# A decoder kernel with retrieved experts: the gather of the products turned round, products as weights and row one-hots as moving data

**Profiler page.** One profiled execution on the slowest core, in us unless ns is written; L12 is line 12 of the kernel. 1 busy time (PEld: TensorE's weight loads), 2 busy tenths in 40 slices (PEclk: granted clock), 3 DMA queues, 4 the chain that ended last, 5 costly groups with the idle time before them and its releaser, 6 DMA issues.

```text
span 501.6 us, 10258 instructions
## 1 busy us (share of the span) xinstructions
PE 389.3 (78%) x4108; PEld 330.2 (66%) x4108; DVE 341.0 (68%) x1065; ACT 205.4 (41%) x356; POOL 33.6 (7%) x40
## 2 busy tenths in 40 slices
PE   3403983955799879974899879987998599995986
PEld 2302762645597758864787767886886478994865
DVE  0295246979748997749738988889369982878501
ACT  1332433770223668650223678531224475401830
POOL 7041000012100000012100000030000000000000
PEclk9655795865579989985579999975689899855989
DMA  8601000061100000450100000450000004500000
GB/s 258 259 0 42 1 1 1 1 276 64 43 1 1 3 2 2 171 192 3 44 2 0 3 3 0 171 190 1 0 1 3 2 2 170 184 8 1 3 1 21
DMA packets 9731, 26.72 MB, mean 53 GB/s; under 512 B 2896, under 2 KB 6480, under 8 KB 7376
## 3 DMA queue, kind: packets, MB, share of 16 engines
q1 hardware_dynamic: 8624, 24.44, 13.1%
q0 software_dynamic: 480, 1.57, 1.0%
q10 hardware_dynamic: 576, 0.01, 0.1%
HBM read 24.83 MB, written 1.18 MB: 52 GB/s over the span
## 4 chain that ended last, share of the span: by engine, by line
PE 53%; DVE 28%; issue 7%; ACT 7%; DMA 3%; DVEq 0%; SPq 0%; ACTq 0%
PE bank L1060 49%; DVE sidx L768 3%; DVE scr L744 3%; DVE wcol L900 2%; PE bank L1155 2%; DVE zsel L873 2%; PE bank L1219 2%; DVE oh_row L839 2%; DVE sval L763 2%; ACT oh_row L535 1%; DMA oh_row<-a_scratch 1%; DMA wa<-attn_WT 1%; DVE bb L737 1%; DVE y L694 1%; ACT sq L438 1%
## 5 line engine op out<-in xcount | busy, mean ns | idle before, releaser
L1060 PE MATMUL bank<-Z,oh_row 128*128 128x32 bf16 x1536 | 91.3, 234 | 18.4 <-DVE zsel L873 12.3
L1060 PEld LDWEIGHTS bank<-Z,oh_row 128*128 128x128 bf16 x1536 | 89.8, 121 | 21.4 <-issue 16.2
L504 ACT CAST Z<-bank 128x512 bf16<-128x512 f32 x96 | 50.5, 596 | 30.7 <-PE bank L1060 26.3
L1060 PE MATMUL bank<-ue,oh_row 128*128 128x256 f32 x256 | 61.2, 387 | 1.1 <-ACT oh_row L535 1.1
L1060 PEld LDWEIGHTS bank<-ue,oh_row 128*128 128x128 f32 x256 | 49.7, 195 | 10.5 <-ACT oh_row L535 1.3
L873 DVE TENSOR_TENSOR zsel<-bank,oh_col 64x256 f32<-64x256 f32 x64 | 37.1, 580 | 19.6 <-PE bank L1060 18.5
L1060 PE MATMUL bank<-aa,wup 128*128 128x256 f32 x128 | 42.5, 506 | 0.9 <-DVE aa L681 0.9
L1060 PE MATMUL bank<-y,mean_w 128*128 128x256 f32 x32 | 14.5, 600 | 36.8 <-DVE y L747 24.8
L1060 PEld LDWEIGHTS bank<-aa,wup 128*128 128x128 f32 x128 | 33.3, 266 | 8.4 <-issue 1.6
L472 ACT ACTIVATE scr<-bank,bup_half 128x256 f32<-128x256 f32 x32 | 15.2, 475 | 55.0 <-PE bank L1060 55.0
L535 ACT COPY oh_row<-bank 128x512 f32<-128x512 f32 x32 | 36.3, 1135 | 2.5 <-PE bank L1219 2.5
(11 more groups left out here) (144 smaller groups left out, 597.5 us busy)
## 6 DMA issues: line engine op xcount, KB each, us to landing
oh_row<-a_scratch SPq DMA_DIRECT2D x16, 1024.0 KB, 6.4
ue<-up_embed SPq DMA_DIRECT2D x1, 2048.0 KB, 9.8
wup<-W_upT SPq DMA_DIRECT2D x1, 1024.0 KB, 8.4
deT<-down_embed_T SPq DMA_DIRECT2D x1, 1024.0 KB, 5.9
out<-ob SPq DMA_DIRECT2D x4, 256.0 KB, 5.7
xT<-xT_in POOLq DMA_DIRECT2D x3, 256.0 KB, 3.3
vT<-ctxT_in POOLq DMA_DIRECT2D x3, 256.0 KB, 3.6
wa<-attn_WT SPq DMA_DIRECT2D x1, 512.0 KB, 6.1
```

The costliest lines, as they stand in the source:

```text
L504: nc.scalar.copy(Z3[:, part, 2 * n:2 * n + 2, :].rearrange("p b t -> p (b t)"), ps_ring[n % 4][:, :]).then_inc(s_zpart[part], 1)
L1060: return nc.tensor.matmul(out_, lhsT, rhs, start=start, stop=stop)
```

**Old kernel.**

- time, median of three runs: 504.58 us
- the profiled execution: time, span: 503.28 us, 501.6 us
- PE (TensorE matmul) busy: 389.3 us (78%)
- DVE (VectorE) busy: 341.0 us (68%)
- ACT (ScalarE) busy: 205.4 us (41%)
- mean granted TensorE clock: 0.798
- chain that ended last: PE 53%, DVE 28%, issue 7%, ACT 7%, DMA 3%

**Computes.**

```python
h = silu(x @ W_up.T + b_up) @ W_down.T + b_down              # 128 features per token
sim = q(h) against keys; scores, idx = top_k(sim, 8)         # 8 heads, two halves
indices = the 8 best of the 64 sums of each head             # 64 experts per token
z = einsum('btd,bthkd->bthk', h, down_embed[indices])        # gather: 64 products per token
z = silu(z * softmax(sc))
out = einsum('bthk,bthkd->btd', z, up_embed[indices])        # spread: weights back to 2048 experts
x = layernorm(x + out)
```

**Change tried.** Each product of the gather now has the 32 products of a pair as stationary and its 128 row one-hots as moving operand, and four pairs fill the four 32-column tiles of the array, so that a bank holds 4 x 128 outputs. VectorE selects with one operation per bank, by comparing a table of columns, broadcast through DRAM like the rows, with a column number per partition; the sum over the columns is four small float32 products per bank on TensorE. The gather gets six banks (one of them twice, two in turn) where it had two. A has a buffer of its own, and all four quarters of the row one-hots are made at the end of the round before. The layer norm's variance is spread over the partitions by its product, so that the step `inv` goes away; the square root's table is loaded ahead of the squares. The loop over rounds is written out.

```diff
             def rows(g):
                 ...
+                for j in range(TILES):
+                    sp.dma_start(b_scratch[bass.ds(g, 1), j].rearrange("o q s -> q (o s)"),
+                                 b16[j:P:TILES, :]).then_inc(s_bscr, 16)
                 ...
                 for n in range(NQ):
-                    if n == NQ // 2:
-
-                        sp.wait_ge(s_out, g * PAR + BASE)
                     ...
+                    if n == 1:
+                        sp.wait_ge(s_bscr, g * 16 * TILES + 16 * TILES)
+                        for j in range(TILES):
+                            tile_rows = slice(j * PAR * NB, (j + 1) * PAR * NB)
+                            sp.dma_start(b_at[tile_rows, :, :].rearrange("p q s -> p (q s)"), ...
+                                             [PAR * NB, T // TILES * P])).then_inc(s_bat, 16)
-            with sp.Fori(0, GROUPS - 2) as g:
-                one_round(g, g + 1, g + 2)
-            one_round(GROUPS - 2, GROUPS - 1, None)
+            for g in range(GROUPS - 1):
+                one_round(g, g + 1, g + 2 if g + 2 < GROUPS else None)
             ...
             # ScalarE
             def mean(g, n):
                 act.wait_ge(s_cen, g * 2 + n + 1)
+                nc.scalar.activation(warm[:, 0:1], eps[:, 0:1], ACT.Sqrt)
                 nc.scalar.activation(sq[:, :, :], (x1, x2)[n][:, :, :], ACT.Square).then_inc(s_sq, 1)
             ...
             # VectorE
             def gather(g, n):
                 dve.wait_ge(s_g, g * NBANK + n + 1 + BASE)
                 ...
-                for r, rows in enumerate(half_rows):
-                    last = nc.vector.tensor_tensor(
-                        zsel[rows, n % 2, :, :], ps[rows, :, r, :],
-                        oh_col[rows, :, n * BANKP:(n + 1) * BANKP].rearrange("p b t -> p t b"), ALU.mult)
-            def gather_sum(g, n):
-                dve.wait_ge(s_gused, g * NBANK + n + 1)
-                nc.vector.tensor_reduce(zs[:, n * BANKP:(n + 1) * BANKP], zsel[:, n % 2, :, :], AX_X, ...
+                nc.vector.scalar_tensor_tensor(
+                    zsel[:, 1 - n % 2, :, :], b_at[:, n * QUADS:(n + 1) * QUADS, :], col_id[:, 0:1],
+                    ps_gather[n][:, :].rearrange("p (q s) -> p q s", s=P), ALU.is_equal, ALU.mult).then_inc(s_gused, 1)
             ...
             def one_round(experts, mixers, ahead):
                 ...
                 mean(mixers, 1)
-                row(experts, 2)
-                row(experts, 3)
                 gather(experts, 3)
-                inv(mixers, 1)
                 ...
-                row(mixers, 0)
-                row(mixers, 1)
+                for n in range(NQ):
+                    row(mixers, n)
                 out_stats(experts, 0)
                 ...
             # TensorE
             def var(g, n):
                 pe.wait_ge(s_sq, g * 2 + n + 1)
-                for r in range(PAR):
-                    for k in range(KC):
-                        last = mm(ps_ln[:, GT + r:GT + r + 1], sq[:, k, r * T:(r + 1) * T], mean_w[:, 0:1], ...
-            def inv(g, n):
-                ...
+                for k in range(KC):
+                    last = mm(ps_ln[:, GT:2 * GT], mean_w[:, :], sq[:, k, :], k == 0, k == KC - 1)
             ...
             def gather(g, n):
-                for i in range(BANKP):
-                    t = n * BANKP + i
-                    o = ps_pair[n % 2][:, i * PAR * NB:(i + 1) * PAR * NB].rearrange("p (r b) -> p r b", r=PAR)
+                for q in range(QUADS):
                     for part in range(3):
-                        last = mm(o, oh_row[:, t, :], Z_of[part][:, t, :, :], part == 0, part == 2)
+                        for j in range(TILES):
+                            t = (n * QUADS + q) * TILES + j
+                            last = mm(ps_gather[n][j * PAR * NB:(j + 1) * PAR * NB, q * P:(q + 1) * P],
+                                      Z_of[part][:, :, t], oh_row[:, t, :], part == 0, part == 2)
+            def gather_sum(g, n):
+                ...
+                pe.wait_ge(s_gused, g * NBANK + n + 1)
+                for q in range(QUADS):
+                    t = (n * QUADS + q) * TILES
+                    last = mm(ps_zs[:, t:t + TILES], zsel[:, 1 - n % 2, q, :], tile_of[:, :], True, True)
             ...
             def one_round(experts, mixers, ahead):
-                for n in range(4):
-                    gather(experts, n)
+                gather(experts, 0)
+                gather(experts, 1)
+                gather(experts, 2)
+                gather_sum(experts, 0)
+                gather(experts, 3)
+                gather_sum(experts, 1)
+                gather(experts, 4)
+                gather(experts, 5)
                 mean(mixers, 1)
+                gather_sum(experts, 2)
+                gather(experts, 6)
                 var(mixers, 1)
-                gather(experts, 4)
-                inv(mixers, 1)
-                gather(experts, 5)
-                up(mixers, 0)
-                up(mixers, 1)
-                gather(experts, 6)
+                gather_sum(experts, 3)
                 gather(experts, 7)
-                up(mixers, 2)
-                up(mixers, 3)
+                for n in range(4, 8):
+                    gather_sum(experts, n)
+                for j in range(4):
+                    up(mixers, j)
```

More of the change, by code:

```diff
@@ L17, in decoder_kernel @@
 def decoder_kernel(nc, xT_in, ctxT_in, attn_WT, attn_b, time_decay, time_first, W_upT, b_up, W_downT, b_down,
-                   W_q, keys_T, down_embed_T, up_embed, out, a_scratch):
+                   W_q, keys_T, down_embed_T, up_embed, out, a_scratch, b_scratch):
     D, TOK = xT_in.shape
@@ L142, in decoder_kernel @@
         a16 = sb("a16", [P, NS], BF16)
+        b16 = sb("b16", [P, NS], BF16)
         esc = sb("esc", [P, PAR * HEADS, K8], F32)
@@ L163, in decoder_kernel @@
         neg_ident = sb("neg_ident", [P, P], BF16)
-        A = oh_row[:, T // 2:T, :].rearrange("p t s -> p (t s)").bitcast(F32).rearrange(
-            "p (b r t) -> p r b t", b=NB, r=PAR)
+        A_own = sb("A", [P, NB, PAR, T], F32)
+        A = A_own[:, :, :, :].rearrange("p b r t -> p r b t")
         AT = sb("AT", [P, 2, QUADS * P], F32)
-        zsel = sb("zsel", [P, 2, BANKP, NB], F32)
+        zsel = AT[:, :, :].rearrange("p n (q s) -> p n q s", s=P)
+        b_at = oh_rowT_own[:, 1].rearrange("p q a t -> p (q a t)").rearrange("p (q s) -> p q s", s=P)
+        lane = sb("lane", [P, 1], I32)
+        col_id = sb("col_id", [P, 1], F32)
+        tile_of = sb("tile_of", [P, TILES], F32)
         zs = sb("zs", [P, T], F32)
@@ L176, in decoder_kernel @@
         vo = sb("vo", [P, PAR], F32)
-        spare = sb("spare", [P, 32], F32)
-        ob = sb("ob", [P, PAR, D], F32)
-        Z_of = [Z3[:, part].rearrange("p b (r t) -> p t r b", r=PAR) for part in range(3)]
+        spare = sb("spare", [P, 64], F32)
+        ob = AT[:, 0, :].rearrange("p (r d) -> p r d", r=PAR)
+        Z_of = [Z3[:, part].rearrange("p b (r t) -> p (b r) t", r=PAR) for part in range(3)]
         bank = [ctx.enter_context(nc.psum_tensor(f"bank{i}", [P, 512], F32)) for i in range(8)]
@@ L186, in decoder_kernel @@
         ps_ln = bank[5]
+        ps_gather = ps_pair + ps_ring + ps_pair
+        ps_zs = bank[0][:, 0:T]
         ps_turn = bank[0]
@@ L245, in decoder_kernel @@
         s_ib = [sem(f"rows_broadcast_quarter{n}") for n in range(NQ)]
+        s_lane = sem("lane_in_tile_ready")
+        s_bscr = sem("cols_in_dram")
+        s_bat = sem("cols_broadcast")
         s_ohr = sem("onehot_row_ready")
@@ L359, in _ @@
                            allow_small_or_imprecise_dtypes=True)
+            nc.gpsimd.memset(tile_of[:, :], 1.0).then_inc(s_zeros, 1)
+            pool.wait_ge(s_zeros, 4)
+            nc.gpsimd.affine_select(out=tile_of[:, :], in_=tile_of[:, :], compare_op=ALU.is_ge, fill=0.0, base=0,
+                                    pattern=[[-PAR * NB, TILES]], channel_multiplier=1).then_inc(s_zeros, 1)
+            pool.wait_ge(s_zeros, 5)
+            nc.gpsimd.affine_select(out=tile_of[:, :], in_=tile_of[:, :], compare_op=ALU.is_ge, fill=0.0,
+                                    base=PAR * NB - 1, pattern=[[PAR * NB, TILES]], channel_multiplier=-1)
+            nc.gpsimd.iota(lane[:, :], [[0, 1]], base=0, channel_multiplier=1)
             nc.gpsimd.iota(row_id[:, :], [[0, 1]], base=0, channel_multiplier=1, allow_small_or_imprecise_dtypes=True)
@@ L399, in _ @@
             load(1)
-            with pool.Fori(0, GROUPS - 2) as g:
-                one_round(g, g + 1, g + 2)
-            one_round(GROUPS - 2, GROUPS - 1, None)
+            for g in range(GROUPS - 1):
+                one_round(g, g + 1, g + 2 if g + 2 < GROUPS else None)
         @block.scalar
@@ L528, in spread @@
                 act.wait_ge(s_a, g * NBANK + n + 1 + BASE)
+                if n == 0:
+                    act.wait_ge(s_store, g * 16 + DMA_BASE)
```

(90 more changed lines are left out.)

47 lines of the change are left out of this document (11 added, 36 removed).

**Effect.** New time over old: 1.068, so slower.

The kernel became slower: 537.5 us, the median of four runs (536.21 to 541.98), against 503.87 us before on the same chip; the ratio is 1.068, 95% interval 1.061 to 1.075. The profiled execution took 537.94 us with a span of 536.1 us, and the granted TensorE clock was 0.800 against 0.798. TensorE is busy 385.6 us (389.3 before) and VectorE 349.6 us (341.0): nearly the same work in 34.5 us more. VectorE is busy longer although the selection became shorter; the norms' new reciprocals of 256 elements (L691) alone take 15.5 us.

What follows compares the result with a forecast made beforehand. TensorE was taken to bound the stretch from layer norm to spread, VectorE those on both sides. From 504.6 us, 21 of gain, 17 of loss and 1 for less idle gave about 500; predicted 501, 80% range 490 to 513.

Steps and rivals of the forecast that it cites:

- the square root's table: On the layer norm's path: loading the table ahead of the squares was charged as 2 us of loss.
- loss at the turns between rounds: Before out_norm and the next scan: late lists and column table add 15 us, in the two rounds where idle doesn't hide them.
- the last turn and gather: After the last round: the last gather was to gain 2 us.
- the gain between the norm and the choice of experts: From layer norm to choice of experts: 6.5 us a round, about 19 us in three, more from VectorE than TensorE.
- TensorE's work in the gather: Eight banks fall from about 23 to 13 us a group; the new sums add up to 15 us; TensorE gains little.
- the lists' delay at the turn: Before VectorE's remaining work: lists three and four and column table, about 2.5 us a megabyte, delay out_norm 7.5 us.
- The 5.3 us in which VectorE had stood idle at the old loop's return: Round two: 5.31 us of issue idle at the loop's return was to hide most of the 7.5 us delay.
- The strongest way to slower: Written-out rounds wait for instructions as often as the loop; broadcasts delay all three rounds by 7 to 8 us: about 511 us.

**Why the prediction was wrong.**

The prediction was 501 us, from 490 to 513, and the kernel took 537.5 us against 503.87 before. It put 21 us of gain, 19 of them in the rounds proper, against 15 us of loss at the turns between rounds and 2 for the square root's table. The gain came out near its size. But the three turns, from VectorE's last write of the chosen experts' slots to the mean of the next round's norm, cost 42 us, and the last turn and gather, put at 2 us of gain, cost 13.6 us.

**The main cause** of the 33.6 us is two delays at the turn of the round, each shown by undoing it alone. VectorE makes the row one-hots of quarters three and four of the token pairs before its remaining work, and waits for their lists: with these two moved behind the second bank of the gather, and nothing else, the kernel took 512.4 us (25.1 us less). And the gather's products, as weights 256 bytes apart in a partition, hold up VectorE and ScalarE while they run: with the products 64 bytes apart, and nothing else, it took 520.3 us (17.2 less), at 272 bytes 520.9. With the order and the 64-byte layout together it took 494.1 us, 1.6% less than the kernel before.

**Right in size: the gain between the norm and the choice of experts.** Said to be 6.5 us a round, about 19 in three; measured from the norm's mean to the slots, 6.6, 6.4 and 3.9 us, 16.9 in all. It stayed in the kernel with both delays removed, 14.4 us. Part of it looks like luck, as it came from a place where the prediction had a cost. It charged 2 us for the square root's table on the norm's path. Before the change VectorE waited 3.7 and 3.2 us in two rounds for ScalarE's square root in the first norm of the group after; the first of these waits is

```profile
191.14 0.17 DVE L672 RECIPROCAL dev<-dev 128x2 f32<-128x2 f32 x1 [3.71 <-ACT dev L443]
```

In the changed kernel, which loads the table ahead, neither wait is left. The third round has no such norm, and there the gain was 3.9 us. No run undid this part of the change alone.

**Near in size: TensorE's work in the gather.** The prediction said that TensorE gains little; it had the eight banks of a gather at about 13 us instead of 23 and the sums at up to 15; measured over four gathers, 54.3 us instead of 91.3 for the products and 50.6 us for the sums, together 13.6 us more than before.

**The step that failed in size: the lists' delay at the turn.** The prediction charged the lists of quarters three and four and the column table as three megabytes at 2.5 us each, the time by which quarter two came behind quarter one: 7.5 us more before out_norm (the layer norm of the finished group) and the next scan. Measured, the last one-hots started 22.7 us after the slots at the second turn against 9.2 before, 13.5 us more, and 12.4 to 13.3 at the others. The rate of a quarter was taken over to a table that is loaded in another form, by four transfers to 32 partitions each. The profile of the changed kernel's transfers from 205 to 240 us (busy share of the DMA engines in tenths, and GB/s, in 40 slices) is

```profile
DMA  0002007599999989998999993100000000000270
GB/s 0 0 9 46 10 9 141 187 421 449 393 449 412 318 178 234 215 215 215 365 365 403 431 421 131 47 28 0 0 0 0 0 0 0 0 0 0 74 245 0
```

At first two quarters pass at 393 to 449 GB/s; then, for five slices, the table brings the rate to 178 to 234, with the engines as busy as before. With the table moved behind the quarters the kernel took 524.5 us, so its place is worth 13.0 us. A smaller part was put at nothing: the column list is written to DRAM by four small transfers ahead of the first list, whose one-hots came 1.2 to 1.9 us later after the slots than before. No run undid that alone.

The Trainium skill, page "SBUF — State Buffer", section "Door 1: The DMA port swizzle (why `[64,N]` ≈ `[32,N]`)", says that a transfer to 32 partitions reaches half of the 16 ports and so about half the rate, 189 GB/s measured for 1 MiB. The 178 to 234 GB/s above, of four such transfers of 256 KB, agree; no run here separates the ports from other reasons.

**The step that was missing: that an instruction may change its duration because of another engine's.** Every term of the sum took the old durations of the WKV instructions. In the changed kernel the product of the update factors took 3.19 us for 0.69, the first step of the quotient 2.85 for 0.69 and the reciprocal of 512 elements 4.77 for 3.35 in the second round: 6.1 us, all on the path to the next norm. With the products 64 bytes apart they took 0.68, 1.58 and 3.35 us there, so 5.2 of the 6.1 us hang on the layout, and this turn became 5.3 us shorter. The spread, from which the new form's price was read, has its weights 64 bytes apart and shows nothing of it. The 5.3 us in which VectorE had stood idle at the old loop's return did hide part of the second turn, as forecast: it lost 11.6 us, the other two 14.7 and 15.7.

**The last turn and gather** was put at 2 us of gain. It has the same wait: out_norm ended 29.2 us after the slots against 19.7, 9.5 us more. The gather behind it then ran at a granted clock of 0.50, the lower level of 1.2 GHz, all but its first bank. The stretch from the changed kernel (us, busy of PE, PEld, DVE, ACT, POOL with counts, clock, DMA share, GB/s):

```profile
466.00:491.00 25.00, 24.73 (x357) 23.51 (x352) 7.84 (x11) 0.00 (x0) 0.00 (x0) 0.50 0.01 3
```

At that clock a bank cost about 1.75 us of products and 1.87 us of sums, 3.6 together, against 2.8 in the old form (four banks in 11.14 us, also at 0.50). There the sums cost more than the turned gather saved. TensorE had stood idle for 10.2 us before the second bank, and the granted clock fell in that time (0.72 over it); but in the kernel before it fell too, from 1.00 before 434 us to 0.50 from 440 us, in the middle of a gather without such a pause. With the one-hots of quarters three and four moved back, out_norm again ended 19.7 us after the slots, the gather ran at 1.00, and the stretch took 46.8 us, as before the change (46.5).

**The strongest way to slower**, written-out rounds that wait for instructions and broadcasts that delay all turns by 7 to 8 us, ended at 511 us. Its second half was the right place at half its size; the first half did not show: the time in which an engine waited for nothing that the profile shows is 6% of the chain that ended last, against 7% before.

**What to carry to other kernels.**

When a price is read from another stage, compare the layout of the operands and not only the shape of the product: weights of the same count and type 256 bytes apart slowed the other engines, and eight unused elements per row ended it. A transfer's rate holds for its form; one that writes fewer partitions, or has a small outermost size, has to be priced from a row of its own kind. And before work is moved ahead in an engine's order, ask what it waits for: everything behind it inherits that wait.

**What the runs showed of the hardware.**

While TensorE ran the gather's products with 32-column weights 256 bytes apart, VectorE's and ScalarE's instructions on their own tiles were held up, some until the products ended. ScalarE's timeline in the changed kernel, beside 1.69 us of gather that began at 222.52, shows the same exponential of 1024 elements twice:

```profile
220.94 1.06 ACT L477 ACTIVATE scr<-scr 128x1024 f32<-128x1024 f32 x1
221.89 2.38 ACT L479 ACTIVATE scr<-scr 128x1024 f32<-128x1024 f32 x1
```

With the products 64 bytes apart both took 1064 ns in the mean, and the gather's weight loads 158 ns instead of 242. At 256 bytes a bank's 48 products also hardly followed TensorE's clock: 1.67 to 1.72 us at a granted clock of 1.00, with the one-hots of quarters three and four moved back, and 1.74 to 1.81 at 0.50 in the changed kernel, where at 64 bytes they took 1.02 and 1.51. Beside the old gather, whose moving operand was the same Z at the same distance, VectorE's instructions kept their durations (0.69 us for the first step of the quotient, 3.35 for the reciprocal). That the engines meet at the same part of the memory is argued from this, not shown.

The Trainium skill, page "SBUF — State Buffer", section "Who interferes with whom", says that TensorE and ScalarE never wait on anyone and that only VectorE and GpSimd can block one another. The 2.38 us for 1.06 above, and their return by a change of layout alone, differ from that, and the measurement decides.
